# AdaLN transformer, two layers: modulation of transposed rows in ScalarE's copy, a reordered beginning, and gates applied by ScalarE

## The chip, the cores and the metric

The kernel runs on one core of a Trainium2 chip. The metric is the time of one execution on the device in microseconds, here the median of three runs.

## The reference, cut to what matters

Two layers work on x of 32 batches x 256 rows x 128 columns in float32. Each layer is modulated by six vectors per batch, made from a conditioning vector c (32 x 128):

```python
mod = (silu(c) @ wmod).reshape(32, 6, 1, 128)       # sa, ca, ga, sb, cb, gb
h = layernorm(x) * (1 + ca) + sa
x = x + ga * attention(h)                            # 16 heads of 8, causal
h = layernorm(x) * (1 + cb) + sb
x = x + gb * experts(h)                              # 8 experts, top 2
```

Layer 0 has attention with normalised q and k and scores capped by tanh, and experts with GELU; layer 1 has plain attention and experts of four products. The experts' output of a row is the sum of its two experts' rows, each times its gate. In the kernel the last step of layer 0, `x + gb * (g0 * y0 + g1 * y1)`, is done while attention of layer 1 runs.

## The kernel before, in words

Every engine has one program, written out by hand, and the engines wait for each other's semaphores. After a beginning (modulation, constants) come, for each layer, attention over the 32 batches, routing, and the experts over 71 tiles of 256 rows; a final stage adds the experts of layer 1 to x.

Attention is a software pipeline. `steps` (L286) runs a step for k = -4 to 38, and in each step an engine does `stage(n, work)` for batch k + n, in an order of its own (L585 GpSimd, L737 ScalarE, L1069 TensorE, L1475 VectorE, L370 SyncE). What the change touches, in the order of a batch's way:

- `front_loads` (L352): SyncE loads x of a batch (layer 0) or the row of gb of layer 0 (`modG`, layer 1), and `modF`, the rows sa and 1 + ca, copied to all 128 partitions.
- `gather_y` (L550) and `combine_y` (L560), layer 1: GpSimd gathers the two expert rows of each of 256 rows by four indirect DMAs into `yin`, multiplies them by the gates G (L567), adds them (L568), multiplies by gb (L569) and adds to x (L571).
- `step_roots` (L1290): VectorE takes means and variances of two batches (L1313, L1315), one for the norm before attention (`mvF`) and one for the norm behind it (`mvB`), and works out the inverse roots by three Newton rounds (L1249 to L1255), in layer 0 together with 64 mean squares of q and k.
- `front_norm` (L1319) writes (x - mean) * root to `hF` and `back_norm` (L1323) to `hB` (both L1286).
- `front` (L505): GpSimd multiplies `hF` by 1 + ca (L511) and adds sa (L512).
- `transposed_h` (L862): TensorE transposes `hF` into PSUM (L869); `copy_h` (L668): ScalarE copies it to `hT` (L671); `qkv_products` (L872).
- `mask` (L525): GpSimd zeroes what is above the diagonal (L531), after ScalarE's exponentials (L714, L717) and before TensorE's `values` (L983). `residual` (L534) adds attention's part to x (L538), `back` (L540) modulates `hB` (L545, L546).
- In layer 1 `four_groups` (L931) gives TensorE six groups of score products (L952, L956), each interleaved with a group for the row maxima (L963, L967, ended by L972), which VectorE reduces in `maxima` (L1363, L1369 and L1373). A group waits for the exponential of the group before it and for the maximum of the group before it.
- `copy_y` (L727, ScalarE) copies the transposed attention output (L730).

The order of ScalarE's work in a step of layer 1 (L757 to L769) matters here: exponential (0,0), copy_qa, copy_o, exponential (0,1), copy_h, exponential (0,2), copy_slots, copy_y, exponential (1,0), (1,1), copy_h2, exponential (1,2), copy_qm.

In the beginning VectorE waits for TensorE's products (L1230), works on the modulation (L1232 to L1242), then on constants (L1258 to L1277). SyncE stores the modulation to DRAM (L339), waits for it and for all constants, writes 1040 KB of empty rows to `x_dram` (L343) and only then loads x and `modF` (L355, L359).

Of the kernel before, what the change touches and what calls it, by code (L numbers as in the profile page):

```python
# [14 lines left out]
NB, S, D, H, HD = 32, 256, 128, 16, 8  # L15
P = 128
# [3 lines left out]
E = 8  # L20
# [86 lines left out]
def adaln_kernel(nc, x, c_t, wmod, wqkv, wo, router, gate_b, exp0, exp1, out):  # L107
# [5 lines left out]
    with ExitStack() as ctx:  # L113
# [30 lines left out]
        modF = [sb(f"modF{i}", [P, 2 * D]) for i in range(2)]  # L144
# [103 lines left out]
        for l in range(2):  # L248
# [4 lines left out]
            for name in own + ("roots_dve", "front_pool", "xn_ready", "h_ready", "hT_psum", "hT_ready", "qkv_psum",  # L253
# [16 lines left out]
        final_in = [(L[0]["front_in"][i], 16 * NB) for i in range(2)] + [(L[0]["modB_in"][i], 16 * (NB // 2)) for i in range(2)] + [  # L270
            (L[0]["scattered"][i], 16 * len(range(i, NJ, 4))) for i in range(4)]
        (gates_in, stored), H2_OUT = L[0]["h2_out"], 16 * (NB // 2)
        L[1]["y_in"] = [sem(f"y_in{i}") for i in range(2)]
# [53 lines left out]
        def _(sp):  # L327
# [9 lines left out]
            sp.wait_ge(setup_dve, 12)  # L337
# [112 lines left out]
        def _(pool):  # L450
# [51 lines left out]
            for l in range(2):  # L502
                q = L[l]

                def front(b):  # L505

                    pool.wait_ge(q["xn_ready"], b.index(2, 2))
                    pool.wait_ge(q["front_in"][b.parity], b.half * 32 + 32)
                    c = Chain(pool, q["front_pool"], 1, b.index)
                    for_all = hF[b.parity][:, :, :]  # L510
                    c.link(nc.gpsimd.tensor_tensor(for_all, for_all, modF[b.parity][:, D:2 * D].unsqueeze(1).to_broadcast([P, 2, D]), ALU.mult))  # L511
                    nc.gpsimd.tensor_tensor(for_all, for_all, modF[b.parity][:, 0:D].unsqueeze(1).to_broadcast([P, 2, D]),  # L512
                                            ALU.add).then_inc(q["h_ready"], 1)
                    c.end()

# [34 lines left out]
                def gather_y(b):  # L550

                    wait(pool, q["combined"], b.index(4, -4))
# [664 lines left out]
        def _(dve):  # L1217
# [43 lines left out]
            for v in (ms[:, :], mvF[:, :, :], mvB[:, :, :]):  # L1261
                link(V.memset(v, 1.0))
# [476 lines left out]
```

## Time and profile before

| | us |
|---|---|
| median of 3 runs (2202.21 to 2212.35) | 2206.02 |
| profiled execution, its own time | 2208.67 |
| profiled execution, span | 2206.6 |

| engine | busy us (share of the span) | instructions |
|---|---|---|
| TensorE | 1716.4 (78%) | 16473 |
| VectorE | 1322.9 (60%) | 3663 |
| ScalarE | 1016.1 (46%) | 1643 |
| GpSimd | 1209.6 (55%) | 1552 |

The span is the time from the first to the last instruction. ScalarE has five table loads in it, 1283 ns each. A busy share is an average over stages with different limits, so it has to be read stage by stage: the beginning ends at about 50 us, attention of layer 0 at 530, routing at 620, its experts at 955, the start of layer 1 at 1009, its attention at 1717, its routing at 1797, its experts at 2152. The granted clock is TensorE's, as a share of 2.4 GHz. In rows of a timeline the bracket at the end is the engine's idle time before the instruction and what ended it; "x8" is a number of merged instructions.

### The profile page before, as it was taken

What the parts mean: (1) busy time and instruction counts of PE and PEld (TensorE: products, weight loads), DVE (VectorE), ACT (ScalarE), POOL (GpSimd) and SP (SyncE); (2) the same over time, 40 slices, a digit from 0 to 9 for tenths busy, and PEclk for the clock granted to TensorE, in tenths of its full rate; (3) what the DMA queues carried; (4) which work ended last, traced back from release to release, by engine and by line L of the source; (5) the groups of instructions that cost most, each with busy time, mean ns of one, the idle gap of its engine ahead of it and who ended that gap; (6) DMA issues with size and microseconds to landing.
All of it is one profiled execution on the core that took longest, in us unless ns stands there. A gap on an engine that the chain in (4) does not pass through costs nothing. (4 is left out here: it accounts for less than half of the span.)

```text
span 2206.6 us, 47931 instructions
## 1 busy us (share of the span) xinstructions
PE 1716.4 (78%) x16473; PEld 1233.7 (56%) x16473; DVE 1322.9 (60%) x3663; ACT 1016.1 (46%) x1643; POOL 1209.6 (55%) x1552
## 2 busy tenths in 40 slices
PE   3777777775369999948888888888888639999990
PEld 1444444443148888824555555555555438888880
DVE  5788888886941212134677777777777423333337
ACT  1989888985442222203343444434444213333336
POOL 2555655653034444354678888888885533343340
PEclk6999999997569999968999999999999569999995
DMA  3111111110026666610011111111110066566657
GB/s 75 33 37 44 41 38 44 42 27 24 0 82 181 191 185 187 173 55 22 26 30 39 43 38 45 39 46 41 38 41 20 29 163 197 194 206 200 198 180 229
DMA packets 144343, 194.29 MB, mean 88 GB/s; under 512 B 18923, under 2 KB 117231, under 8 KB 144160
## 3 DMA queue, kind: packets, MB, share of 16 engines
q1 hardware_dynamic: 125792, 156.71, 22.8%
q0 software_dynamic: 17280, 34.64, 6.1%
q8 instruction: 110, 1.80, 0.3%
q10 hardware_dynamic: 1088, 0.53, 0.2%
q14 instruction: 73, 0.60, 0.1%
HBM read 154.88 MB, written 37.85 MB: 87 GB/s over the span
## 5 line engine op out<-in xcount | busy, mean ns | idle before, releaser
L531 POOL TENSOR_SCALAR_AFFINE_SELECT probs_all<-probs_all 128x512 f32<-128x512 f32 (+1 forms) x384 | 304.9, 799 | 238.6 <-ACT probs_all L714 118.9
L717 ACT ACTIVATE probs_all<-ps 128x1024 f32<-128x1024 f32 x192 | 196.5, 1024 | 258.2 <-PE ps L952 151.7
L1169 PE MATMUL ps<-xT,probs_all 128*128 128x256 f32 x1136 | 285.5, 395 | 38.4 <-issue 17.0
L651 POOL DMA_INDIRECT y_dram<-yo,ids x142 | 139.5, 982 | 228.9 <-issue 198.5
L1169 PEld LDWEIGHTS ps<-xT,probs_all 128*128 128x128 f32 x1136 | 208.6, 193 | 81.2 <-issue 34.7
L1640 DVE COPY xT<-ps 128x256 f32<-128x256 f32 x142 | 60.2, 424 | 315.2 <-PE ps L1157 315.2
L1193 PE MATMUL ps<-probs_all,tanh 128*128 128x128 f32 x1704 | 213.5, 275 | 1.8 <-DVE yo L1661 1.2
L1193 PEld LDWEIGHTS ps<-probs_all,tanh 128*128 128x128 f32 x1704 | 207.0, 192 | 6.0 <-issue 1.5
L1369 DVE TENSOR_REDUCE QKx<-ps 128x4 f32<-128x1024 f32 x128 | 156.8, 1225 | 76.6 <-PE ps L972 75.3
L714 ACT ACTIVATE probs_all<-tanh 128x1024 f32<-128x1024 f32 x192 | 198.4, 1072 | 0.0
L952 PE MATMUL ps<-QT,KT_all 32*128 32x256 f32 x1024 | 159.5, 429 | 48.7 <-ACT QT L699 24.8
L705 ACT ACTIVATE tanh<-ps 128x1024 f32<-128x1024 f32 x192 | 186.4, 1032 | 10.9 <-PE ps L903 10.9
L814 ACT ACTIVATE tanh<-ps 128x1024 f32<-128x1024 f32 x71 | 72.7, 1023 | 243.3 <-PE ps L1193 223.1
L631 POOL DMA_INDIRECT xg<-h_dram,idx x142 | 136.0, 958 | 79.2 <-POOL idx L627 55.8
L963 PE MATMUL ps<-KT_all,QTa 32*128 32x256 f32 x1024 | 157.6, 428 | 11.1 <-DVE QKx L1369 8.9
L556 POOL DMA_INDIRECT yin<-y_dram,slots x128 | 123.2, 962 | 64.8 <-issue 34.0
L996 PE MATMUL ps<-probs_all,Vx 128*32 128x256 f32 x2048 | 155.5, 398 | 2.5 <-POOL probs_all L531 2.3
L952 PEld LDWEIGHTS ps<-QT,KT_all 32*128 32x128 f32 x1024 | 104.3, 201 | 79.7 <-issue 55.1
L822 ACT ACTIVATE tanh<-ps,probs_all 128x256 f32<-128x256 f32 x142 | 59.5, 470 | 183.7 <-PE ps L1169 183.7
L1373 DVE TENSOR_REDUCE QKx<-ps 128x8 f32<-128x1024 f32 x64 | 78.4, 1225 | 107.1 <-PE ps L972 107.1
L1179 PE MATMUL ps<-oT,probs_all 128*128 128x256 f32 x568 | 134.4, 379 | 0.1
L1179 PEld LDWEIGHTS ps<-oT,probs_all 128*128 128x128 f32 x568 | 102.5, 190 | 11.3 <-issue 0.3
(276 smaller groups left out, 3697.0 us busy)
## 6 DMA issues: line engine op xcount, KB each, us to landing
probs_all<-exp SPq DMA_DIRECT2D x71, 707.0 KB, 4.2
probs_all<-exp SPq DMA_DIRECT2D x71, 512.0 KB, 4.2
modB<-mod_dram SPq DMA_DIRECT2D x64, 192.0 KB, 3.2
xg<-x_dram SPq DMA_DIRECT2D x71, 130.0 KB, 3.5
y_dram<-yo SPq DMA_DIRECT2D x71, 128.0 KB, 3.9
modF<-mod_dram SPq DMA_DIRECT2D x64, 128.0 KB, 3.6
probs_all<-y_dram SPq DMA_DIRECT2D x32, 256.0 KB, 3.9
X<-x SPq DMA_DIRECT2D x32, 128.0 KB, 2.8
```

What stands on the lines that cost most here:

```text
L531: nc.gpsimd.affine_select(out=v, in_=v, compare_op=ALU.is_ge, fill=0.0, base=0, pattern=[[0, v.shape[1]], [1, P]], channel_multiplier=-1). ...
L651: nc.gpsimd.indirect_dma_start(out=y_dram[1][:, :], out_offset=bass.IndirectOffsetOnAxis(ids[j % 8][:, s_:s_ + 1], 0), in_=yo[j % 4][:, s_ ...
L705: nc.scalar.activation(tanh[f][:, :], ps[:, 2 * f:2 * f + 2, :].rearrange("p a b -> p (a b)"), ACT.Tanh, scale=QK_SCALE / SOFTCAP).then_in ...
L714: nc.scalar.activation(dst, tanh[f][:, :], ACT.Exp, scale=SOFTCAP).then_inc(q["exp_done"][f], 1)
L717: nc.scalar.activation(dst, ps[:, 0:2, :].rearrange("p a b -> p (a b)"), ACT.Exp, scale=QK_SCALE).then_inc(q["exp_done"][f], 1)
L952: last = nc.tensor.matmul(ps[:, i, v * S:(v + 1) * S], KTf[b.parity][rows, 2 * kind + v, 0:P], QTm[b.parity][rows, kind * S:(kind + 1) * S ...
L963: nc.tensor.matmul(ps[:, 2 + i, v * S:(v + 1) * S], QTx[rows, kind_x * S + P:(kind_x + 1) * S], KTf[x.parity][rows, 2 * kind_x + v, :], st ...
L996: last = nc.tensor.matmul(o, v[:, 0, :], probs[f][:, first:first + S], start=f == 0 and kind == 0, stop=False)
L1169: last = nc.tensor.matmul(o[:, f * ST:(f + 1) * ST], we[j.slot(4)][:, f * P:(f + 1) * P], xT[j.phase % 2][:, :], start=True, stop=True)
L1179: last = nc.tensor.matmul(ps[:, 6, g * ST:(g + 1) * ST], we[j.slot(4)][:, at:at + P], hz[j.phase % 2][:, f * ST:(f + 1) * ST], start=f == ...
L1193: last = nc.tensor.matmul(ps[:, bank, s_ * P:(s_ + 1) * P], hid[j.phase % 2][:, h0 + f * ST + s_ * P:h0 + f * ST + (s_ + 1) * P], we[j.slo ...
L1369: ins = V.reduce_max(QKs[:, b.parity, 1, 0, 8 * kind + 4 * half:8 * kind + 4 * half + 4, HD], ps[:, 2:4, :].rearrange("p r (v n) -> p (r v ...
```

## The change

- TensorE makes sa and ca of both layers also in transposed form, one column per batch (`modT`, 128 partitions x 2 layers x 2 x 32). `copy_h` becomes `Identity` with 1 + ca as scale and sa as bias, one value a partition. `front`, its semaphore and the loads of `modF` go. TensorE's transposition waits for `front_norm` itself.
- In the beginning VectorE does the constants first, then `modT`, then the modulation; SyncE loads x of batches 0 and 1 at once; the store of empty rows moves behind attention of layer 0; VectorE leaves out the first, empty `step_roots`.
- In layer 1 ScalarE multiplies the gathered rows by their gates (`gate_y`, four instructions, after `copy_y` and before exponential (1,0)); GpSimd's product (L567) goes, and `combine_y` waits for `y_gated`.

```diff
-        modF = [sb(f"modF{i}", [P, 2 * D]) for i in range(2)]
+        modT = sb("modT", [P, 2, 2, NB])
...
+            for i in range(2):
+                load_x(Batch(0, i))
             for l in range(2):
+                sp.wait_ge(setup_dve, 22 + 6 * l + 6)
                 sp.dma_start(mod_dram[l * NB:(l + 1) * NB, :], probs[1][0:NB, l * 768:(l + 1) * 768]).then_inc(mod_in, 16)
             sp.wait_ge(mod_in, 64)
             sp.wait_ge(setup_dma, 64)
-            sp.wait_ge(setup_dve, 27)
-            sp.dma_start(x_dram[E * REGION:ROWS, :].rearrange("(n p) c -> p n c", p=P),
-                         tail[:, :].unsqueeze(1).to_broadcast([P, E * TB, D + 2])).then_inc(tail_in, 16)
...
                 def front_loads(b):
-                    wait(sp, q["h_ready"], b.index(1, -1))
                     if l == 0:
-                        sp.dma_start(Xt[:, ds(b.index(S), S)].rearrange("p (t c) -> p t c", t=2),
-                                     x[ds(b.index(S), S), :].rearrange("(t p) c -> p t c", p=P)).then_inc(q["front_in"][b.parity], 16)
+                        if b.half > 0:
+                            wait(sp, q["xn_ready"], b.index(2, -2))
+                            load_x(b)
                     else:
+                        wait(sp, q["combined"], b.index(3, -3))
                         sp.dma_start(modG[b.parity][:, :], rows(0, b, 5 * D, D)).then_inc(q["front_in"][b.parity], 16)
-                    sp.dma_start(modF[b.parity][:, :], rows(l, b, 0, 2 * D)).then_inc(q["front_in"][b.parity], 16)
...
                 if l == 0:
+                    sp.wait_ge(setup_dve, 15)
+                    sp.dma_start(x_dram[E * REGION:ROWS, :].rearrange("(n p) c -> p n c", p=P),
+                                 tail[:, :].unsqueeze(1).to_broadcast([P, E * TB, D + 2])).then_inc(tail_in, 16)
...
-                def front(b):
-
-                    pool.wait_ge(q["xn_ready"], b.index(2, 2))
-                    pool.wait_ge(q["front_in"][b.parity], b.half * 32 + 32)
-                    c = Chain(pool, q["front_pool"], 1, b.index)
-                    for_all = hF[b.parity][:, :, :]
-                    c.link(nc.gpsimd.tensor_tensor(for_all, for_all, modF[b.parity][:, D:2 * D].unsqueeze(1).to_broadcast([P, 2, D]), ALU.mult))
-                    nc.gpsimd.tensor_tensor(for_all, for_all, modF[b.parity][:, 0:D].unsqueeze(1).to_broadcast([P, 2, D]),
-                                            ALU.add).then_inc(q["h_ready"], 1)
-                    c.end()
...
-                    pool.wait_ge(q["y_in"][b.parity], b.half * 64 + 64)
-                    pool.wait_ge(q["front_in"][b.parity], b.half * 32 + 32)
-                    c = Chain(pool, q["combined"], 4, b.index)
+                    pool.wait_ge(q["y_gated"], b.index(4, 4))
+                    pool.wait_ge(q["front_in"][b.parity], b.half * 16 + 16)
+                    c = Chain(pool, q["combined"], 3, b.index)
                     both = yin[b.parity][:, :, :, :]
-                    gates = G[0][:, :].rearrange("p (k t) -> p k t", k=2)[:, :, ds(b.index(2), 2)]
-                    c.link(nc.gpsimd.tensor_tensor(both, both, gates.unsqueeze(3).to_broadcast([P, 2, 2, D]), ALU.mult))
...
-                    nc.scalar.activation(hT[:, :, :], ps[:, 4, 0:S].rearrange("p (t c) -> p t c", t=2), ACT.Copy).then_inc(q["hT_ready"], 1)
+                    nc.scalar.activation(hT[:, :, :], ps[:, 4, 0:S].rearrange("p (t c) -> p t c", t=2), ACT.Identity,
+                                         scale=modT[:, l, 1, b.index():b.index() + 1], bias=modT[:, l, 0, b.index():b.index() + 1]).then_inc(q["hT_ready"], 1)
...
+                def gate_y(b):
+
+                    act.wait_ge(q["y_in"][b.parity], b.half * 64 + 64)
+                    for k in range(2):
+                        for t in range(2):
+                            v, at = yin[b.parity][:, k, t, :], b.index(2, k * NT + t)
+                            nc.scalar.activation(v, v, ACT.Copy, scale=G[0][:, at:at + 1]).then_inc(q["y_gated"], 1)
...
                         stage(-1, copy_y)
+                        stage(4, gate_y)
                         stage(0, exponential, 1, 0)
...
             for l in range(2):
+                for part in range(2):
+                    last = nc.tensor.matmul(ps[:, 4, (2 * l + part) * NB:(2 * l + part + 1) * NB],
+                                            probs[0][:, l * 768 + part * D:l * 768 + (part + 1) * D],
+                                            tanh[1][:, l * NB:(l + 1) * NB], start=True, stop=True)
+            last.then_inc(setup_pe, 1)
...
                 def transposed_h(b):
-                    pe.wait_ge(q["h_ready"], b.index(1, 1))
+                    pe.wait_ge(q["xn_ready"], b.index(2, 2))
...
+            dve.wait_ge(setup_pe, 1)
+            by_part = ps[:, 4, 0:4 * NB].rearrange("p (l s b) -> p l s b", l=2, s=2)
+            link(V.tensor_copy(modT[:, :, 0, :], by_part[:, :, 0, :]))
+            link(V.tensor_scalar(modT[:, :, 1, :], by_part[:, :, 1, :], 1.0, None, ALU.add))
...
-                    if b.index() >= NB + 2:
+                    if b.index() < -3 or b.index() >= NB + 2:
                         return
```

## Rows read from the trace of the kernel before

**Rows 1.** Stretches: us, PE, PEld, DVE, ACT, POOL busy (instructions), PEclk, DMA share, GB/s.
```profile
50.00:530.00 480.00, 370.02 (x4888) 230.55 (x4884) 408.83 (x1098) 429.27 (x567) 276.65 (x372) 0.96 0.13 38
530.00:620.00 90.00, 35.76 (x132) 18.77 (x132) 79.84 (x318) 36.47 (x115) 3.40 (x5) 0.50 0.01 3
...
1009.40:1716.80 707.40, 607.69 (x7402) 388.53 (x7402) 513.74 (x1298) 294.91 (x428) 550.42 (x682) 0.97 0.13 37
```

**Rows 2.** Timeline of the beginning: start us, us, engine, line, operation.
```profile
7.53 0.29 POOL L483 TENSOR_SCALAR_AFFINE_SELECT before<-before 128x128 bf16<-128x128 bf16 x1
...
11.18 1.93 DVE L1232 COPY probs_all<-ps 32x768 f32<-32x768 f32 x2 [11.18 <-PE ps L857]
...
16.83 0.35 DVE L1258 CAST iota_f<-iota_i 128x357 f32<-128x357 int32 x1
...
21.07 0.07 DVE L1277 MEMSET hot<- 128x12 uint32 x1
...
29.07 0.49 DVE L1313 BATCH_NORM_STATS2 stF<-X 128x6 f32<-128x128 f32 x2 [4.31 <-DMA modF<-mod_dram]
...
34.17 0.72 POOL L511 TENSOR_TENSOR hF<-hF,modF 128x256 f32<-128x256 f32 x1 [23.49 <-DVE hF L1286]
...
35.84 0.66 PE L869 MATMUL ps<-identf,hF 128*128 128x128 f32 x2 [24.69 <-POOL hF L512]
```

**Rows 3.** ScalarE's line 730 from 125 to 500 us: durations, first and last start; waits.
```profile
L730 ACT ACTIVATE yT<-ps x25: 383/383/386, 131.8 to 491.9; 128x256 f32<-128x256 f32 x25
...
  PE ps L1017: 31.4, 21
```

**Rows 4.** Line 1286 (both normalisations) from 100 to 480 us: min, median, max ns.
```profile
L1286 DVE TENSOR_SCALAR hF<-X,mvF,roots x52: 336/340/348, 100.2 to 476.5; 128x128 f32<-128x128 f32 x52
L1286 DVE TENSOR_SCALAR hB<-X,mvB,roots x52: 854/871/893, 100.9 to 477.7; 128x128 f32<-128x128 f32 x52
```

**Rows 5.** Timeline of a period of layer 0, VectorE and GpSimd.
```profile
270.19 0.68 DVE L1332 TENSOR_TENSOR qk<-qkv 128x512 f32<-128x512 f32 x1
...
273.92 1.09 DVE L1249 TENSOR_SCALAR roots<-ms 128x64 f32<-128x64 f32 x1
...
269.48 0.63 POOL L531 TENSOR_SCALAR_AFFINE_SELECT probs_all<-probs_all 128x512 f32<-128x512 f32 x1 [0.30 <-ACT probs_all L714]
270.35 1.11 POOL L538 TENSOR_TENSOR X<-X,attn 128x256 f32<-128x256 f32 x1 [0.24 <-DVE attn L1396]
...
272.82 2.13 POOL L531 TENSOR_SCALAR_AFFINE_SELECT probs_all<-probs_all 128x1024 f32<-128x1024 f32 x2
```

**Rows 6.** Timeline of a period of layer 1, ScalarE, GpSimd and TensorE.
```profile
1452.28 0.39 ACT L730 ACTIVATE yT<-ps 128x256 f32<-128x256 f32 x1
1452.83 1.02 ACT L717 ACTIVATE probs_all<-ps 128x1024 f32<-128x1024 f32 x1 [0.17 <-PE ps L952]
...
1449.76 0.94 POOL L556 DMA_INDIRECT yin<-y_dram,slots  x1 [0.30 <-issue]
...
1454.49 0.48 PE L952 MATMUL ps<-QT,KT_all 32*128 32x256 f32 x2 [0.20 <-DVE QKx L1369]
```

**Rows 7.** ScalarE's operations: line 822, and line 843 in the last chain.
```profile
L822 ACT ACTIVATE tanh<-ps,probs_all x142: 465/470/474, 1801.7 to 2147.0; 128x256 f32<-128x256 f32 x142
...
2165.15 32.83 ACT probs_all L843 x112
```

**Rows 8.** Stretches of one period each in layer 1, columns as in rows 1.
```profile
1395.20:1418.90 23.70, 20.78 (x245) 13.38 (x244) 19.62 (x45) 9.66 (x14) 20.47 (x26) 0.93 0.15 44
...
1442.00:1464.40 22.40, 19.25 (x244) 12.47 (x244) 17.97 (x45) 9.56 (x15) 19.01 (x24) 1.00 0.13 38
```

**Rows 9.** First gather of layer 1 and its first reader; a scatter's time to landing.
```profile
955.31 0.94 POOL L556 DMA_INDIRECT yin<-y_dram,slots  x1 [0.30 <-issue]
957.82 1.04 POOL L567 TENSOR_TENSOR yin<-yin,G 128x512 f32<-128x512 f32 x1 [1.57 <-DMA yin<-y_dram,slots]
...
y_dram<-yo,ids POOLq DMA_INDIRECT x142, 3.4
```

More of the change, by code:

```diff
@@ L252, in adaln_kernel @@
                     "up_act", "z_ready", "mid_psum", "s_ready", "ids_ready", "ranking", "ranked", "tops_ready"))[l]
-            for name in own + ("roots_dve", "front_pool", "xn_ready", "h_ready", "hT_psum", "hT_ready", "qkv_psum",
+            for name in own + ("roots_dve", "xn_ready", "hT_psum", "hT_ready", "qkv_psum",
                                "qkv_ready", "qk_ready", "v_ready", "o_ready", "ot_psum", "y_ready", "yT_psum", "yT_ready", "proj_psum",
@@ L269, in adaln_kernel @@
         L[1]["rows_out"], tail_in = L[1]["h2_out"], sem("tail_in")
-        final_in = [(L[0]["front_in"][i], 16 * NB) for i in range(2)] + [(L[0]["modB_in"][i], 16 * (NB // 2)) for i in range(2)] + [
+        final_in = [(L[0]["front_in"][i], 16 * (NB // 2)) for i in range(2)] + [(L[0]["modB_in"][i], 16 * (NB // 2)) for i in range(2)] + [
             (L[0]["scattered"][i], 16 * len(range(i, NJ, 4))) for i in range(4)]
         (gates_in, stored), H2_OUT = L[0]["h2_out"], 16 * (NB // 2)
+        L[1]["y_gated"] = sem("y_gated")
         L[1]["y_in"] = [sem(f"y_in{i}") for i in range(2)]
@@ L550, in gather_y @@
                 def gather_y(b):
-                    wait(pool, q["combined"], b.index(4, -4))
+                    wait(pool, q["combined"], b.index(3, -3))
                     passed(pool, pool_passed)
@@ L591, in step @@
                         stage(1, values)
-                        stage(3, front)
                         stage(0, mask, 0, 1)
@@ L600, in step @@
                         stage(0, mask, 0, 1)
-                        stage(3, front)
                         stage(0, mask, 0, 2)
@@ L853, in _ @@
             for l in range(2):
+                for part in range(2):
[3 more added lines that the diff above has]
+            last.then_inc(setup_pe, 1)
+            for l in range(2):
                 sc = tanh[1][:, l * NB:(l + 1) * NB]
@@ L1277, in _, with rsqrt @@
             link(V.memset(hot[0][:, :, 0, :], 0.0))
+            dve.wait_ge(setup_pe, 1)
+            by_part = ps[:, 4, 0:4 * NB].rearrange("p (l s b) -> p l s b", l=2, s=2)
+            link(V.tensor_copy(modT[:, :, 0, :], by_part[:, :, 0, :]))
+            link(V.tensor_scalar(modT[:, :, 1, :], by_part[:, :, 1, :], 1.0, None, ALU.add))
+            for l in range(2):
+                dve.wait_ge(setup_pe, l + 2)
+                link(V.tensor_copy(probs[1][0:NB, l * 768:(l + 1) * 768],
+                                   ps[0:NB, 2 * l:2 * l + 2, :].rearrange("p a b -> p (a b)")[:, 0:768]))
+                sc = m[:, l, 1:5:3, :]
+                link(V.tensor_scalar(sc, sc, 1.0, None, ALU.add))
+                g = m[:, l, 2:6:3, :]
+                sign = tmp[:, l, :, :]
+                link(V.tensor_scalar(sign, g, 0.0, 2.0, ALU.is_ge, ALU.mult))
+                link(V.tensor_scalar(sign, sign, 1.0, None, ALU.subtract))
+                link(V.scalar_tensor_tensor(g, g, -1.0, g, ALU.mult, ALU.max))
+                link(V.scalar_tensor_tensor(g, g, 0.25, sign, ALU.max, ALU.mult))
+            def rsqrt(c, *sources):
+                n = 4 + 64 * (len(sources) > 2)
+                r, v, i0, a = [roots[:, i, 0:n] for i in range(4)]
+                c.link(*[V.tensor_scalar(roots[:, 1, at:at + w], src, k, eps, ALU.mult, ALU.add) for src, k, eps, at, w in sources])
+                c.link(V.tensor_scalar(i0.bitcast(i32), v.bitcast(i32), 1, None, ALU.arith_shift_right))
+                c.link(V.tensor_scalar(r.bitcast(i32), i0.bitcast(i32), -1.0, float(MAGIC), ALU.mult, ALU.add))
+                for _ in range(3):
+                    c.link(V.tensor_tensor(a, r, r, ALU.mult))
+                    c.link(V.scalar_tensor_tensor(a, a, -0.5, v, ALU.mult, ALU.mult))
+                    c.link(V.scalar_tensor_tensor(r, a, 1.5, r, ALU.add, ALU.mult))
             assert n >= 27
@@ L1299, in step_roots @@
                         return
-                    c = chain["r"] = Chain(dve, q["roots_dve"], ROOTS[l], lambda steps_, n_: b.index(steps_, 4 * steps_ + n_))
+                    c = chain["r"] = Chain(dve, q["roots_dve"], ROOTS[l], lambda steps_, n_: b.index(steps_, 3 * steps_ + n_))
                     norms = []
```

35 lines of the change are left out of this document (8 added, 27 removed).

## The prediction, made before the change was run

> **What bounds the kernel now.** I read the stretches first, to see which engine fills each stage. In the first attention stage ScalarE is busy 89% and VectorE 85% of the time, in the second TensorE 86%, GpSimd 78%, ScalarE 42% [rows 1]. Busy shares don't say who is late, so I then read one period of each stage as a timeline, and the waits.
>
> The beginning is a chain on VectorE. It waits for the modulation products until 11.18, spends 5.6 us on them, 4.3 us on constants, and then sits idle until 29.07, because rows of x and their modulation rows are asked for only when all this is stored. The first normalised rows (34.1) then pass two GpSimd operations before TensorE turns them at 35.84 [rows 2].
>
> In attention of layer 0 a period is 15.0 us (24 of them between 131.8 and 491.9), and ScalarE stands still in it once, before the copy of y: 31.4 us in 21 waits, 1.5 each [rows 3]. Behind that wait is VectorE, which has almost no gap. Some of its time is not work: the second normalisation (hB) takes 0.87 us an operation, the first one (hF), of the same shape, 0.34. All 52 of each are like that [rows 4]. The hB pair starts when GpSimd starts on hF, and a root operation on 128x64 takes 1.09 us while GpSimd runs two masks [rows 5]. VectorE is held until the GpSimd operation ends.
>
> In attention of layer 1 GpSimd looks like the bound: 20.5 us busy in a period of 23.7, without the gaps between its gathers [rows 8]. But hardly anybody waits for it. What repeats is a ring: a group of score products, ScalarE's exponential beside VectorE's maximum, the next group. TensorE's fifth group starts at 1454.49, released by VectorE's maximum; the exponential that it needs too ran from 1452.83 to 1453.85 and leaves about 0.5 us of slack [rows 6].
>
> **The change, part by part.** *Beginning.* VectorE starts with the constants when GpSimd's mask is done (7.8), needs 4.3, then two small copies of the transposed modulation (0.3 us each; nearest rows below and above are a root operation of 0.2 and a 0.96 us copy), then 5.6: done at 18.4. x for batches 0 and 1 is loaded long before. The step of roots with nothing in it is skipped. Statistics begin at 18.4 for 29.07: 10.65. The four extra small matmuls go first on TensorE, about 1.4 us, and VectorE comes for the rest only at 12.8, so they cost nothing. TensorE takes hF directly, 1.7 less (34.17 to 35.84), of which VectorE's second batch, next in its queue, lets through some 1.1. Together **-11.7**. The ends are -10 and -13. On SP's queue the store of empty rows moves behind attention of layer 0, to a stretch in which DMA is busy 1% [rows 1]; its cover is the routing, and without it it would cost its own 8 us. SP's later x loads wait for xn_ready, a step earlier than they are needed. Half of the per-batch modulation loads go, which nothing waited for after the start.
>
> *Front off GpSimd, layer 0.* Two GpSimd operations of 0.75 us go in each step. They were off the path by themselves; what can count is the 2 x 0.53 = 1.07 us by which they hold VectorE [rows 4]. Upper end: all of it in the 27 steps that have both normalisations, 28.9. Lower end: follow the row order. VectorE would reach the product of rows (270.19) at about 269.2, ahead of the mask that starts at 269.48, and now it is the mask that is held, to about 270.5. The residual after it starts no earlier than today (270.35) but runs 0.7 instead of 1.11, so statistics start 0.3 earlier at most. GpSimd's next pair of masks (272.82, 2.13 us) moves only 0.1, since its own chain of residual and modulation is ahead of it, and holds the roots until it ends [rows 5]. That leaves 0.1 a step. I take 0.3, one more root operation slipping in between two masks, nearer to the lower end because the masks follow ScalarE's clock and not VectorE's: **-8.1** (0.3 x 27). A loss is excluded by nothing but ScalarE: its copy of h now has a scale and a bias by pointer. A copy takes 383 ns, an operation of the same 128x256 with one pointer 470 [rows 3, 7], so two add about 0.18 us, inside the wait of 1.5; without that cover it would be 5 us.
>
> The Trainium skill (SBUF — State Buffer, "Who interferes with whom") says that a VectorE operation in a two-port mode, or with two SBUF inputs, and a GpSimd operation exclude each other for a whole instruction, whichever came second. The 0.87 beside 0.34 agrees. By that rule alone one would book the whole 28.9 and the sum would be the first rival's.
>
> *Gates on ScalarE, layer 1.* GpSimd loses one operation of 128x512 and two of 128x256, some 2.6 us of its period. It was rarely waited for; I book -1 for the periods in which its lateness shows. ScalarE gets four operations of 128x128 with a pointer, spaced 0.293 us (112 in 32.83) [rows 7], put after the copy of y and before the fourth exponential, and the wait for the gathered rows with them. Queued behind it are the exponentials of the second half, the copy of h2 and the copy of Q. Copy of y can be followed at 1452.58; four operations later it is 1453.75, the exponential ends at 1454.77 instead of 1453.85, and TensorE starts at about 1454.92 instead of 1454.49: 0.43 a step [rows 6], and everything after it in the ring shifts. Some periods have TensorE's clock for a part at its lower level, 1.2 instead of 2.4 GHz (granted 0.93; 23.7 us instead of 22.4; 9 of the 22 periods read [rows 8]); TensorE did the same work in the periods before they fell as in those before they didn't. There TensorE is later and a step costs 0.07. For 28 gated steps: 17 x 0.43 + 11 x 0.07 = **+8.1**. The wait for rows adds nothing if they land within 2.82 us of the start of the last gather (1449.76 to 1452.58). At the start of layer 1, alone, that took 2.51 (955.31 to 957.82) [rows 9]. There three serial steps grow by 0.2 each: **+0.6**.
>
> The longer copy of h comes here before a wait for scores and costs nothing. Experts and the final stage are untouched.
>
> **Sum:** -11.7 - 8.1 - 1 + 8.1 + 0.6 = -12.1 us. The profiled execution took 2208.67 (span 2206.6), 2.65 above the median of 2206.02; taken off the median this is **2194**.
>
> **The rivals.** *All of the held time comes back* (0.23). For: every one of the 52 hB operations is long, and ScalarE has 1.5 us free. Against: the masks. -11.7 - 28.9 + 7.7 gives 2173.
>
> *Nothing comes back in layer 0* (0.20): another GpSimd operation holds VectorE instead. -11.7 + 7.7 gives 2202.
>
> *Rows land late* (0.10), the slower side. ScalarE works in order, so with rows missing at the gates it stands still with three exponentials behind it, which GpSimd never did to anybody. For: a scatter from GpSimd lands 3.4 us after its issue in the median [rows 9], 0.58 beyond the limit. Then a step costs 1.01, 28 steps 28.3, and with nothing from layer 0 the sum is -11.7 + 0.6 + 28.3 = +17: 2223. It decides from a landing of 3.2 us on, where the cost of 28 steps passes 22 us. Against: in this part of the period little else moves, and GpSimd, relieved, issues the gathers earlier.
>
> *More periods at the lower clock* (0.04). If the other 17 gated periods fall too, each is 1.3 longer less 0.36 that the gates then don't cost: +16, 2210. The count may also fall; both lie in the range.
>
> *Identity isn't in the loaded table* (0.01): two table loads of 1.28 (the five of the page) a batch, 64 batches, +164, 2358. Against it: 142 Identity operations beside Silu without a load of their own [rows 7]. The Trainium skill (ScalarE: Activation LUTs, "Table sets: the hidden batching unit") counts identity among the functions of every set, which agrees.
>
> **How the numbers follow.** The forecast has 0.42, with a range of its own of 2187 to 2202. What a measurement of this kernel can tell from no change is about 0.5%, 11 us: faster is below 2195, slower above 2217. The forecast lies on that edge, so I split it 0.23 faster, 0.19 same. With the first rival (0.23), and the second (0.02 and 0.18), the clock (0.04 same), late rows (0.10) and tables (0.01) it makes 0.48 faster, 0.41 same, 0.11 slower. The range from 2168 to 2214 holds the first two rivals, the clock, and both ends of layer 0; it leaves out late rows and tables.
>
> **What would show it.** Statistics of batch 0 begin near 18.4 and TensorE's first h near 23.5. In layer 0 hB takes 0.34 an operation; then the period tells the cases apart: 14.7 is mine, 14.0 all of it, 15.0 nothing, and the wait before the copy of y shrinks with it. In layer 1 the fourth exponential follows the gates with no gap, the fifth group is released by ScalarE and no longer by VectorE, and full-clock periods are about 22.8. A wait for DMA before the gates beyond the first steps would mean late rows. I am wrong if the beginning gives less than 10, or if layer 1 gets shorter.

## The result, and the profile after

The changed kernel takes 2178.26 us in the median (2174.76 to 2183.51, 4 runs), the kernel before 2208.43 beside it (2202.21 to 2212.35, 4 runs): ratio 0.9868, 95% interval 0.9836 to 0.99. The profiled execution took 2178.59 with a span of 2176.5: 30.1 us less than before, where -12.1 was forecast. In a later series, beside eleven executions of the kernel before, it was 25.3 us (`after_again`, 2178.79 and 2204.07). Ratios here and below leave out executions in a slower state of the chip; only front_late had such, two of its six, the profiled one among them.

To see where, I cut each span at four instructions that both kernels have: ScalarE's first and last copy of y (`copy_y`) in layer 0, and its first and last copy of Q (`copy_qm`) in layer 1. All in us:

| part of the span | before | after | difference | forecast |
|---|---|---|---|---|
| start to the first copy of y | 73.75 | 62.05 | -11.7 | -11.7 |
| to the last copy of y (31 periods of layer 0) | 457.64 | 438.37 | -19.3 | -8.1 |
| to the first copy of Q in layer 1 | 478.01 | 478.99 | +1.0 | +0.6 |
| to the last copy of Q (31 periods of layer 1) | 707.36 | 705.78 | -1.6 | +7.1 |
| to the end | 489.84 | 491.31 | +1.5 | 0 |

Each column of times is one profile, and profiles of the same code differ. Over the fourteen profiles of this document the third part, of which only the start of layer 1 differs in code, runs from 475.8 to 480.4, and the last, which is the same in all, from 478.4 to 491.3. Attention of layer 1, with unchanged code, takes 702.3 to 707.4 in four of them, and the one of the kernel before is the longest. So -11.7 and -19.3 are clear, while +1.0, -1.6 and +1.5 can't be told from no change.

The beginning, as a timeline of the kernel after:

```profile
18.27 0.41 DVE L1276 SCALAR_TENSOR_TENSOR probs_all<-probs_all 32x256 f32<-32x256 f32 x1
18.86 0.49 DVE L1326 BATCH_NORM_STATS2 stF<-X 128x6 f32<-128x128 f32 x2 [0.18 <-DVE probs_all L1276]
...
23.73 0.66 PE L879 MATMUL ps<-identf,hF 128*128 128x128 f32 x2 [10.24 <-DVE hF L1299]
...
24.43 0.56 ACT L663 ACTIVATE hT<-ps,modT 128x256 f32<-128x256 f32 x1 [18.17 <-PE ps L879]
```

The statistics follow VectorE's own last modulation step with no wait for a transfer (18.86, forecast 18.4, before 29.07), and TensorE takes hF straight from VectorE (23.73, forecast 23.5; [rows 2]). The copy of h takes 0.56 with its two pointers, 0.18 more than a copy of its size with none [rows 3]. The Trainium skill (ScalarE: Activation LUTs, "What ACT_TABLE_LOAD costs") has about 93 ns for each such operand: two would be 0.19, and the trace agrees.

Layer 0: both normalisations from 100 to 450 us (min, median, max ns), and what ended ScalarE's idle time before the copy of y from 115 to 470:

```profile
L1299 DVE TENSOR_SCALAR hF<-X,mvF,roots x50: 336/340/345, 102.2 to 446.2; 128x128 f32<-128x128 f32 x50
L1299 DVE TENSOR_SCALAR hB<-X,mvB,roots x50: 340/345/347, 102.8 to 446.8; 128x128 f32<-128x128 f32 x50
```

```profile
L731 ACT ACTIVATE yT<-ps x25: 383/383/385, 117.5 to 461.0; 128x256 f32<-128x256 f32 x25
...
  PE ps L1027: 20.0, 25
```

hB has fallen from 0.87 to 0.34 us [rows 4], and ScalarE's wait from 1.5 to 0.8 each [rows 3]. A period is 14.32 us where most were 15.12. Sixteen periods of each kernel in one row (us; PE, PEld, DVE, ACT, POOL busy, granted clock, DMA share, GB/s), first before, then after:

```profile
161.75:402.13 240.38, 185.53 (x2468) 116.37 (x2468) 211.66 (x561) 215.35 (x288) 141.82 (x193) 0.98 0.14 41
```

```profile
146.21:375.32 229.11, 185.70 (x2468) 113.02 (x2468) 191.11 (x561) 216.13 (x288) 122.02 (x160) 1.00 0.12 34
```

With the same 561 instructions VectorE is busy 11.94 us a period instead of 13.23: 1.28 less, which is not only the 1.07 of hB. ScalarE's 13.5 didn't move.

Layer 1, one period of the kernel after, ScalarE and TensorE:

```profile
1401.55 0.39 ACT L731 ACTIVATE yT<-ps 128x256 f32<-128x256 f32 x1
1401.82 1.28 ACT L700 ACTIVATE yin<-yin,G 128x128 f32<-128x128 f32 x4
1402.99 1.02 ACT L718 ACTIVATE probs_all<-ps 128x1024 f32<-128x1024 f32 x1
...
1404.06 0.48 PE L962 MATMUL ps<-QT,KT_all 32*128 32x256 f32 x2 [0.49 <-ACT probs_all L718]
```

```profile
1391.09:1413.75 22.66, 19.07 (x238) 12.22 (x238) 15.63 (x45) 10.74 (x19) 16.84 (x22) 1.00 0.13 37
```

The exponential follows the four gates with no gap, and ScalarE now releases the fifth group, where VectorE's maximum did [rows 6]. The price is there: a period at the full clock takes 22.66, before 22.36. But of the 2nd to 28th period of layer 1 only 2 have a granted clock below 1.00; before, 10 had, and those take 23.0 to 23.7 [rows 8]. From 1000 to 1650 us ScalarE waits for a transfer before the gates only twice, 0.8 us in all, so late rows are out.

### The profile page after: what moved, and what is told of

It is laid out like the page before. It is cut to its first block and busy times, and to the rows that moved or that the text cites. A ratio compares the mean times of both kernels' runs of the same rounds, so it can differ in the third digit from the quotient of the medians.

```text
span 2176.5 us, 47757 instructions
## 1 busy us (share of the span) xinstructions
PE 1702.1 (78%) x16481; PEld 1220.0 (56%) x16481; DVE 1278.3 (59%) x3638; ACT 1056.3 (49%) x1771; POOL 1088.1 (50%) x1392
## 5 line engine op out<-in xcount | busy, mean ns | idle before, releaser
L527 POOL TENSOR_SCALAR_AFFINE_SELECT probs_all<-probs_all 128x512 f32<-128x512 f32 (+1 forms) x384 | 316.7, 832 | 378.2 <-ACT probs_all L715 220.6
L962 PE MATMUL ps<-QT,KT_all 32*128 32x256 f32 x1024 | 152.3, 413 | 59.2 <-ACT probs_all L718 31.6
L973 PE MATMUL ps<-KT_all,QTa 32*128 32x256 f32 x1024 | 151.1, 414 | 10.9 <-DVE QKx L1382 5.8
L962 PEld LDWEIGHTS ps<-QT,KT_all 32*128 32x128 f32 x1024 | 99.0, 192 | 88.5 <-ACT probs_all L718 47.5
```

Of the source, the lines that this page charges most:

```text
L527: nc.gpsimd.affine_select(out=v, in_=v, compare_op=ALU.is_ge, fill=0.0, base=0, pattern=[[0, v.shape[1]], [1, P]], channel_multiplier=-1). ...
L962: last = nc.tensor.matmul(ps[:, i, v * S:(v + 1) * S], KTf[b.parity][rows, 2 * kind + v, 0:P], QTm[b.parity][rows, kind * S:(kind + 1) * S ...
L973: nc.tensor.matmul(ps[:, 2 + i, v * S:(v + 1) * S], QTx[rows, kind_x * S + P:(kind_x + 1) * S], KTf[x.parity][rows, 2 * kind_x + v, :], st ...
```

## The experiments

Each was run beside the kernel before. "First y", "layer 0" and "layer 1" are the first, second and fourth part of the table above; "lowered" counts the periods with a granted clock below 1.00 among the 2nd to 28th of layer 1, "full" is the median of the others. The parts and the counts come from one profile each.

| kernel | median us | ratio (95%) | first y | layer 0 (typical period) | layer 1 | full | lowered |
|---|---|---|---|---|---|---|---|
| before | 2200.02 to 2208.43 | 1 | 73.75 | 457.64 (15.12) | 707.36 | 22.36 | 10 |
| after | 2178.26 | 0.9868 (0.9836 to 0.99) | 62.05 | 438.37 (14.32) | 705.78 | 22.66 | 2 |
| swap_norms | 2198.26 | 0.9969 (0.9949 to 0.9988) | 74.14 | 450.48 (14.78) | 704.26 | 22.35 | 8 |
| idle_front | 2194.79 | 0.9963 (0.9947 to 0.9979) | 62.28 | 453.25 (14.96) | 704.52 | 22.65 | 2 |
| gates_on_gpsimd | 2183.07 | 0.9903 (0.9878 to 0.9928) | 61.99 | 438.58 (14.33) | 714.63 | 22.36 | 8 |
| gates_later | 2171.95 | 0.9851 (0.9824 to 0.9878) | 61.54 | 439.36 (14.33) | 702.02 | 22.51 | 4 |
| begin_only | 2194.56 | 0.9969 (0.9951 to 0.9988) | 67.36 | 461.34 (15.13) | 702.30 | 22.36 | 7 |
| gate_only | 2210.27 | 1.0043 (1.0025 to 1.0062) | 72.22 | 459.71 (15.12) | 710.06 | 22.65 | 7 |
| residual_first | 2162.16 | 0.9827 (0.9803 to 0.9851) | 61.61 | 426.72 (13.80) | 705.69 | 22.66 | 2 |
| front_late | 2250.48 | 1.0179 (1.013 to 1.0227) | 73.80 | 513.25 (17.06) | 703.15 | 22.36 | 6 |
| after_again | 2178.79 | 0.9874 (0.9842 to 0.9907) | 61.21 | 440.12 (14.33) | 705.85 | 22.66 | 2 |
| combined | 2163.2 | 0.9804 (0.9769 to 0.9839) | 61.97 | 425.50 (13.79) | 701.16 | 22.52 | 3 |
| gates_last | 2263.6 | 1.0252 (1.0216 to 1.0288) | 62.01 | 426.01 (13.80) | 807.24 | | all |
| idle_front_l1 | 2173.23 | 0.9869 (0.9839 to 0.9899) | 62.39 | 438.40 (14.32) | 708.64 | 22.66 | 5 |

**swap_norms**: the kernel before, with the two normalisations in the other order.

```diff
-                        stage(3, front_norm)
                         stage(-2, back_norm)
+                        stage(3, front_norm)
```

> Kernel before, with VectorE doing the second normalisation (hB) ahead of the first (hF) in layer 0, so that GpSimd's two operations on hF start only when both are done; nothing else is changed. Theory A (VectorE was held by these two operations): hB falls from 0.87 to 0.34 us an operation, the period of layer 0 from 15.1 to about 14.3, the total by 18 to 21 us, ratio to before 0.991. Theory B (the gain of layer 0 came from hF going straight to TensorE, or from the loads left out): the period stays at 15.1 and the ratio is 1.000.

```profile
L1286 DVE TENSOR_SCALAR hB<-X,mvB,roots x52: 336/340/346, 100.5 to 470.3; 128x128 f32<-128x128 f32 x52
L1286 DVE TENSOR_SCALAR hF<-X,mvF,roots x52: 340/345/348, 101.1 to 470.9; 128x128 f32<-128x128 f32 x52
```

Nothing is left out and no work is moved off an engine, yet the second normalisation takes 0.34: what made it slow was only that GpSimd's product ran beside it. Theory A has hB right and the period wrong: it is 14.78 for 14.3, so 0.34 of the 0.80 a period came. Its timeline shows what is left, VectorE and GpSimd:

```profile
260.23 0.63 POOL L531 TENSOR_SCALAR_AFFINE_SELECT probs_all<-probs_all 128x512 f32<-128x512 f32 x1 [0.80 <-ACT probs_all L714]
260.81 0.85 POOL L522 COPY Vx<-qkv 128x256 f32<-128x256 f32 x1
264.43 0.73 POOL L511 TENSOR_TENSOR hF<-hF,modF 128x256 f32<-128x256 f32 x1 [2.77 <-DVE hF L1286]
...
253.75 0.49 DVE L1313 BATCH_NORM_STATS2 stF<-X 128x6 f32<-128x128 f32 x2 [0.71 <-POOL X L538]
260.33 1.07 DVE L1340 TENSOR_TENSOR qk<-qkv,roots 128x512 f32<-128x512 f32 x1
...
266.19 0.92 DVE L1332 TENSOR_TENSOR qk<-qkv 128x512 f32<-128x512 f32 x1
```

VectorE's product of q, k and the roots (0.69 alone, 1.07 here) still meets GpSimd's mask (1,0), and then holds GpSimd's copy of V (0.39 alone, 0.85 here). The masks behind the front meet the product for the mean squares (0.68 alone, 0.92 here). And the statistics (shown from the period before) now wait 0.71 us for the residual, where they waited 0.17 for VectorE's own product before.

**idle_front**: the changed kernel, with two GpSimd products of the front's size, on tiles that nobody reads, where the front stood in layer 0.

```diff
+                    for i in range(2):
+                        nc.gpsimd.tensor_tensor(idle_a[:, :, :], idle_a[:, :, :], idle_m[:, :].unsqueeze(1).to_broadcast([P, 2, D]),
+                                                ALU.mult).then_inc(idle_sem, 1)
...
                         stage(1, values)
+                        stage(3, idle_front)
```

> Kernel after, with two GpSimd products on tiles that nobody reads, in the place and at the time of the two operations on hF; TensorE still takes hF directly and nothing is loaded for them. Theory A: hB is again 0.87 us, the period of layer 0 is 15.1 instead of 14.3, the total some 20 us above the kernel after, ratio to before about 0.995. Theory B: period 14.3, ratio 0.987 as after.

```profile
L1313 DVE TENSOR_SCALAR hB<-X,mvB,roots x52: 338/860/892, 104.2 to 474.4; 128x128 f32<-128x128 f32 x52
```

hB is slow again (0.86), the period goes back to 14.96, and 14.9 of the 19.3 us of layer 0 are lost. No data pass between these products and anything else, so it is GpSimd's being busy beside VectorE that costs these, not the data's way. Theory A had 15.1; the other 0.16 a period isn't accounted for.

**gates_on_gpsimd**: the changed kernel with `gate_y` gone and GpSimd's product of 128x512 back in `combine_y`, so the change without its third part.

```diff
-                    pool.wait_ge(q["y_gated"], b.index(4, 4))
+                    pool.wait_ge(q["y_in"][b.parity], b.half * 64 + 64)
...
+                    c.link(nc.gpsimd.tensor_tensor(both, both, gates.unsqueeze(3).to_broadcast([P, 2, 2, D]), ALU.mult))
...
-                        stage(4, gate_y)
```

> Kernel after, with the product with the gates back on GpSimd (one operation of 128x512) and none on ScalarE. If the four operations on ScalarE are what lengthened the full-clock periods of layer 1, these fall from 22.65 to 22.1 to 22.4. Theory C (the number of periods with a lowered clock, 10 of 31 before and 3 or 4 after, hangs on the length of the period): they come back, and the total stays within 5 us of after. Theory D (their number fell because GpSimd had less to do, or by chance): they stay few, and the total is 8 us below after, ratio to before 0.983.

Full-clock periods are back at 22.36, as reckoned, but layer 1 is 8.9 us longer. Six of its periods take 25.0 to 25.3. The rows that make one long, VectorE, GpSimd and TensorE, and the stretches of a normal and of a long period:

```profile
1237.49 2.66 DVE L1434 TENSOR_TENSOR tanh<-LG 128x256 f32<-128x256 f32 x1
1240.08 0.94 DVE L1435 TENSOR_TENSOR tanh<-LG 128x256 f32<-128x256 f32 x1
1240.94 1.21 DVE L1383 TENSOR_REDUCE QKx<-ps 128x4 f32<-128x1024 f32 x1
...
1238.46 0.40 POOL L518 COPY Vx<-qkv 128x256 f32<-128x256 f32 x1
1238.83 1.03 POOL L563 TENSOR_TENSOR yin<-yin,G 128x512 f32<-128x512 f32 x1
...
1242.30 0.50 PE L963 MATMUL ps<-QT,KT_all 32*128 32x256 f32 x2 [1.89 <-DVE QKx L1383]
```

```profile
1390.33:1412.69 22.36, 19.06 (x238) 12.28 (x238) 15.58 (x45) 9.71 (x14) 17.83 (x23) 1.00 0.13 38
1228.05:1253.08 25.03, 20.70 (x245) 13.10 (x244) 20.29 (x45) 9.71 (x14) 18.30 (x23) 0.93 0.12 34
1228.05:1242.30 14.25, 10.67 (x123) 6.96 (x123) 13.09 (x36) 7.28 (x11) 11.22 (x14) 1.00 0.11 31
1242.30:1246.10 3.80, 3.80 (x36) 2.10 (x36) 2.82 (x6) 1.02 (x1) 2.80 (x6) 0.55 0.05 17
```

The same comparison in the kernel after:

```profile
1241.20 1.64 DVE L1433 TENSOR_TENSOR tanh<-LG 128x256 f32<-128x256 f32 x1
```

Where GpSimd has no front, its masks, its copy of V and the product with the gates run without a pause from 1236.8 to 1239.9. VectorE's comparison of the logits starts beside the second mask and ends only at 1240.15, behind the product. In the kernel after it is held too, behind the mask and the copy, but for 1 us less (1.64); where nothing stands beside it, it takes 0.42. The maximum behind it is late, and TensorE stands still for 1.89 us. The granted clock was 1.00 up to there and 0.55 in the next 3.8 us; in all six long periods it falls within 0.5 us of the end of such a wait. So with the front gone, taking the gates off GpSimd is worth 8.9 us here. Theory C's count came true (8), but six of the eight are these.

**gates_later**: the changed kernel with the gates behind exponential (1,0).

```diff
-                        stage(4, gate_y)
                         stage(0, exponential, 1, 0)
+                        stage(4, gate_y)
```

> Kernel after, with ScalarE's four gate operations behind exponential (1,0), in a gap of 1.3 to 1.9 us before exponential (1,1), instead of ahead of it. If the 0.3 us a period is the delay of exponential (1,0), full-clock periods fall to 22.4 or less and the fifth group of score products is again released by VectorE's maximum; total 8 us below after, ratio to before 0.983. If theory C holds, more periods with a lowered clock take that back and the ratio is 0.985 to 0.99.

Layer 1 is 3.8 us shorter than after. The fifth group is again released by VectorE's maximum, but the full-clock periods lose only half of their 0.30, and four are lowered instead of two.

**begin_only**: the kernel before with the beginning's order alone (constants first, x loaded first, the store of empty rows moved behind attention of layer 0, the empty step of the roots left out).

```diff
-            sp.wait_ge(setup_dve, 12)
+            for i in range(2):
+                load_x(Batch(0, i))
...
-                    if b.index() >= NB + 2:
+                    if b.index() < -3 or b.index() >= NB + 2:
```

> The kernel before with its beginning alone reordered (VectorE's constants ahead of the modulation, rows of x loaded first, the wait of the first matmuls moved, no steps of the roots below -3); the rows are still shifted and scaled by GpSimd, and the gates still are GpSimd's. If the parts of the change add up: ScalarE's first copy of yT at 62 us in place of 73.75 (-11.7), a step of layer 0 still 15.1 us in the middle, layer 1 still with 8 to 12 periods at a lowered clock; total 2192, ratio 0.9945. If the beginning's gain instead needs the transposed modulation (TensorE's first transposition waits for GpSimd's two products on hF and for two loads more): first copy at 63.5 to 65, ratio 0.9955.

```profile
17.68 0.41 DVE L1269 SCALAR_TENSOR_TENSOR probs_all<-probs_all 32x256 f32<-32x256 f32 x1
22.94 0.48 DVE L1319 BATCH_NORM_STATS2 stF<-X 128x6 f32<-128x128 f32 x2 [4.85 <-DMA modF<-mod_dram]
```

```profile
29.47 0.66 PE L875 MATMUL ps<-identf,hF 128*128 128x128 f32 x2 [18.17 <-POOL hF L518]
```

Both theories missed: -6.4 instead of -11.7 or -9 to -10. The statistics wait 4.85 us for `modF`, whose way leads over the modulation stored in DRAM. They don't read it, but x and `modF` are counted on one semaphore. The reordering opens 6 us; the other 5 came with the transposed modulation, which takes both the loads and GpSimd's two products out of the start. How much a semaphore of its own for x would have given wasn't run.

**gate_only**: the kernel before with the gates alone moved to ScalarE, ahead of exponential (1,0).

```diff
+                        stage(4, gate_y)
                         stage(0, exponential, 1, 0)
```

> The kernel before with the gates alone moved: four scalings of ScalarE behind the copy of yT in a step of layer 1, ahead of the exponential (1,0); one product of GpSimd less. Theory C (the longer period keeps TensorE's granted clock up): full-clock periods 22.66 us, at most 4 of 27 at a lowered clock, layer 1 from the first to the last copy of QTm 704 to 707 against 707.4 before: a total within 3 us of the kernel before, ratio 0.9985 to 1.001. Rival (the fewer lowered periods of the changed kernel come from GpSimd's front leaving layer 1, not from the gates): 22.66 a period and still 8 or more lowered, layer 1 at 713 to 716: ratio 1.003. In both layer 0 is as before (15.1 a step).

Alone, this part costs: in the medians 10.3 us against the kernel before beside it (ratio 1.0043). Layer 1 takes 710.06, which is 2.7 to 7.8 us more than the four profiles with its code unchanged (707.36, 704.26, 702.30, 703.15). The periods are 22.65, yet 7 are lowered. The theory that the longer period keeps the clock up is refuted.

**residual_first**: the changed kernel with GpSimd's residual ahead of the mask (1,1) in layer 0.

```diff
-                        stage(0, mask, 1, 1)
                         stage(-1, residual)
+                        stage(0, mask, 1, 1)
```

> The changed kernel with GpSimd's residual put ahead of the mask (1,1) in a step of layer 0, instead of behind it. In the trace of the changed kernel the residual starts 1.1 us after VectorE's attn, because the mask stands ahead, and VectorE then waits 0.71 for it before the statistics. If that wait lies on the path that sets a step of layer 0: statistics 0.7 earlier against y, period 13.6 to 13.9 in place of 14.3, layer 0 10 to 20 us shorter, total 2160 to 2168, ratio to the kernel before 0.980. If ScalarE's and TensorE's chain (yT waited for 0.81 a step) sets it: 14.3 stays, or grows by up to 0.3 as TensorE waits for the later mask; total 2178 to 2188, ratio 0.987 to 0.991.

The statistics in the kernel after, and here:

```profile
264.96 0.49 DVE L1326 BATCH_NORM_STATS2 stF<-X 128x6 f32<-128x128 f32 x2 [0.71 <-POOL X L534]
```

```profile
259.84 0.49 DVE L1326 BATCH_NORM_STATS2 stF<-X 128x6 f32<-128x128 f32 x2 [0.17 <-DVE ms L1347]
```

```profile
145.24:366.59 221.35, 184.60 (x2468) 112.21 (x2469) 191.98 (x561) 216.31 (x289) 118.88 (x160) 1.00 0.13 35
```

That wait lay on the path: a period is 13.80, layer 0 11.7 us shorter than after. VectorE's work didn't change (12.00 busy a period), only its wait went. ScalarE is busy 13.52 of 13.83 us now, so little is left in layer 0 without taking work off it.

**front_late**: swap_norms, with GpSimd's front behind its `back`, at the end of its step.

```diff
-                        stage(3, front)
                         stage(0, mask, 0, 1)
...
                         stage(-2, back)
+                        stage(3, front)
```

> The kernel before with back_norm ahead of front_norm in VectorE's step of layer 0 (as in swap_norms, where hB was 340 ns and a step 14.78), and GpSimd's two products on hF put behind its back, at the step's end, instead of between values and the masks. Neither norm is held by GpSimd's products on hF, and masks (0,1), (1,1), residual and back no longer queue behind them. Theory A' (0.35 of the 0.8 us a step came from the held norm, the rest from what queues behind GpSimd's front: slots product held 1.07 by values, product for ms 0.91 and residual late): step 14.3 to 14.5, layer 0 at 440 to 445, total 2186 to 2190, ratio 0.991 to 0.994. Rival (the masks pushed back by 1.45 now hold or starve others, GpSimd's time itself counts): step 14.8 or more, layer 0 450 or more, total 2197 or more, ratio 0.997 to 1.0.

Theory A' missed. The rival has the direction, but a period is 17.06 where it said 14.8 or more, and even the shortest execution (2221.11) is longer than any of the kernel before beside it. The longest waits of these engines (us in total, times, longest) from 125 to 480 us:

```profile
DVE rec L1385 <- PE ps L1010: 56.0, 21, 2.7
ACT qkv L687 <- PE ps L878: 47.2, 42, 2.1
PEld ps L869 <- POOL hF L512: 29.3, 21, 1.4
PE ps L869 <- POOL hF L512: 27.4, 21, 1.3
```

The front now ends after TensorE wants to transpose hF. TensorE waits up to 1.3 us there, ScalarE up to 2.1 behind it, in order, and the granted clock from 125 to 480 us is 0.80, so part of the length is the clock's. It says nothing on how much the queue behind the front costs, which was its question.

**after_again**, **combined**, **gates_last**: the changed kernel itself; with the orders of residual_first and gates_later together; and the latter with the gates behind exponential (1,1) too.

```diff
                         stage(0, exponential, 1, 0)
                         stage(0, exponential, 1, 1)
+                        stage(4, gate_y)
```

> The changed kernel itself, beside the next two on one chip, with a profile of its own. First copy of yT at 61 to 62, step of layer 0 14.32, layer 0 437 to 440, full-clock periods of layer 1 22.66; ratio 0.984 to 0.990. Theory C (the number of falls of TensorE's clock in layer 1 belongs to this arrangement, not to chance of one profile): 1 to 3 of 27 periods at a lowered clock again. If it is chance: 5 or more.

> The changed kernel with both orders that measured shorter: the residual ahead of the mask (1,1) in layer 0, and the gates behind exponential (1,0) in layer 1. If the two add: step of layer 0 13.8, layer 0 427, full-clock periods 22.36 to 22.51 with 3 to 5 lowered, layer 1 702; about 15 us below the changed kernel, ratio to before 0.977 to 0.981. If the later gates only trade periods against falls of the clock (net nothing): as residual_first, ratio 0.981 to 0.985.

> As combined, but with the gates behind exponential (1,1) too. In the trace of gates_later GpSimd waits 2.5 us for ScalarE's last scaling; by this order 3.5 to 4.9 more, and VectorE's statistics, GpSimd's masks (1,0) and (1,1) and back stand behind it. If GpSimd's lateness then sets the period: full-clock periods 23.5 or more, layer 1 720 or more, ratio 0.985 or more. If layer 1 has room there: 22.36 a period, and as many falls as without gates on ScalarE (7 or more): layer 1 at 702 to 705, ratio as combined.

The changed kernel repeats itself to 0.3 us in span, with 2 lowered periods again. The two orders add in the parts of the span (425.5 and 701.2), but the median, 2163.2, isn't below residual_first's 2162.16, measured on another chip; their intervals overlap, so which of the two is faster stays open. Both beat the changed kernel: none of their executions takes more than 2170.41, and none of its ten takes less than 2174.76. gates_last is far worse:

```profile
1408.31 0.73 POOL L562 TENSOR_TENSOR ycomb<-yin 128x256 f32<-128x256 f32 x1 [4.98 <-ACT yin L700]
```

GpSimd stands still 4.98 us for the last gate, and the mask (1,0), `back` and the mask (1,1) queue behind it. TensorE waits for the mask up to 2.1 us, and a period takes 25 to 28 us (28 of the 31), at a granted clock of 0.75 to 0.93.

**idle_front_l1**: the changed kernel with the two unread products in layer 1 instead of layer 0.

```diff
                         stage(0, mask, 0, 1)
+                        stage(3, idle_front)
                         stage(0, mask, 0, 2)
```

> The changed kernel with two GpSimd products (128x256) on tiles that nobody reads in each step of layer 1, at the place where its front stood; layer 0 untouched (14.32 a step). So far the kernels with both the gates on ScalarE and no front on GpSimd in layer 1 show 1 or 2 falls of TensorE's clock among the 27 periods in the middle, the others (front alone off, gates alone moved, neither) 7 to 10, although TensorE's own idle places are the same in gate_only and in the changed kernel. If GpSimd's operations in layer 1 are what brings the falls back: 6 or more lowered periods, full-clock ones 22.66, layer 1 at 710 to 713, total 2183 to 2187, ratio 0.989 to 0.991. If they are not (chance, or where hF is written): 1 to 3 lowered, layer 1 705 to 707, ratio 0.985 to 0.989.

Five lowered periods (six if the 3rd to 29th are counted) and 708.6: between the two expectations, nearer to the first, and the ratio, 0.9869, is the changed kernel's own. It settles nothing.

## Why the prediction was right in part, and where it failed

*Beginning*: right, and begin_only shows that it is a joint gain of two parts of the change. That it agrees to 0.1 us is luck: the statistics came 10.2 earlier for 10.65, and with the old beginning the first copy of y lies between 72.22 and 74.14 in four profiles.

*Front off GpSimd, layer 0*: this is the step that failed. The mechanism was right and the term mis-sized: 0.3 us a step was taken, 0.8 measured (15.12 to 14.32), -19.3 in place of -8.1. The walk along the rows stopped at GpSimd's pair of masks (2.13 us). Measured from VectorE's product y, the root operation held by them ends 0.29 earlier than before, where 0.1 was worked out. Of the 1.07 of hB, 0.54 went into a longer wait for the residual (0.71 for 0.17) and 0.22 into a longer hold of the first root operation (0.96 for 0.74). Behind the pair I allowed for one root operation that slips in between two masks, and 0.3 in all. In the trace of before, three more operations are held there, 0.68, 0.60 and 0.78 where they take 0.23, 0.23 and 0.69. After, one is. That made up 0.51 a period, more than the first part. In the kernel after, these are the masks (0,0) and (1,0):

```profile
256.09 0.63 POOL L527 TENSOR_SCALAR_AFFINE_SELECT probs_all<-probs_all 128x512 f32<-128x512 f32 x1 [2.03 <-ACT probs_all L715]
257.52 1.03 POOL L527 TENSOR_SCALAR_AFFINE_SELECT probs_all<-probs_all 128x512 f32<-128x512 f32 x1 [0.80 <-ACT probs_all L715]
...
256.19 0.62 DVE L1287 TENSOR_TENSOR roots<-roots 128x68 f32<-128x68 f32 x1
...
257.36 0.69 DVE L1353 TENSOR_TENSOR qk<-qkv,roots 128x512 f32<-128x512 f32 x1
```

The second mask (1.03 for 0.63) is now the one that waits, because VectorE's product started first. swap_norms and idle_front show the cause by two ways: the hold alone moves a period by 0.3 to 0.6, whoever does the work. The first rival, all of it coming back, asked for a period of 14.0 and 28.9 us; two thirds of that came, and by another way than the rival's, since only 0.29 of the 1.07 came through directly. Most of the rest went into the wait for the residual, which residual_first takes away. The price for the kernel came only from following both orders through the whole period. The rule on the port that VectorE and GpSimd share (the Trainium skill, SBUF — State Buffer, "Who interferes with whom") is that the one that starts first has it for a whole instruction and the other is blocked; the pairs shown here for layer 0 agree, in both directions.

*Gates on ScalarE, layer 1*: this term failed too. The ring, the new releaser and the direction of the price were right, its size somewhat high (0.30 a full-clock period for 0.43). The exponential came as late as worked out; TensorE starts 0.05 us after it ends, where I had taken 0.15. What failed is the account over the stage, +7.1. The profiles say -1.6, which as said can't be told from zero: kernels with layer 1 as before take 702.3 to 707.4, those with it as after 704.5 to 705.9. So neither did the +7.1 come, nor is it shown that layer 1 got shorter, by which I had said I would be wrong. Two things were missing. The front's leaving layer 1 was booked at nothing and GpSimd's lateness at -1, but without the front and with the gates on GpSimd the stage is 714.63, so the move is worth 8.9 there; alone, on the kernel before, it costs 2.7 to 7.8. And the lowered periods are 2, where the four profiles with layer 1 as before have 10, 8, 7 and 6; I had held that they could fall, but put no term in the sum for it.

*Start of layer 1*: +1.0 for +0.6, within what such profiles differ by. *Rows late*: no, two waits of 0.8 us in all.

**Open.** What decides how many periods fall to the lower clock. The 2 is no chance of one profile (four profiles, of three kernels with the gates ahead of exponential (1,0) and GpSimd without front in layer 1, show 2 each). The gates' move alone doesn't give it (7). The front's leaving alone shows 8, but six of these stand behind the long waits of TensorE, and 2 are left. In gate_only and after, TensorE's idle places in a full-clock period are the same to 0.02 us, so its pattern in one period doesn't tell. All kernels with GpSimd's front or the idle products in layer 1 have 5 to 10, so its load there may be part of it; that isn't shown.

## What to carry to other kernels

When an engine that shares a port is relieved, walk the whole period for every pair that overlaps, not only the longest held operation: here half of the gain lay in three short ones further on. Then look for the next wait in the queue, and try the order first: exchanging two lines took 0.3 us a period off the kernel before and 0.5 off the changed one, where moving the work took 0.8. Parts of a change can be worth more together than apart (the gates' move costs layer 1 at least 2.7 us alone and gains 8.9 with the front gone), so an ablation that takes one part away and one that adds it alone answer different questions. And profile unchanged code more than once before you read a difference of 2 us from two profiles.

## What the runs showed of the hardware

A hold goes both ways and is decided by who starts first: the same GpSimd mask takes 0.63 or 1.03 us, and the same VectorE comparison 0.42 or 2.66. In the latter case (gates_on_gpsimd) VectorE didn't get in between three GpSimd operations that followed each other without a pause, which is more than the one instruction of the rule cited above. And TensorE's clock in a stage with the same work for it fell to its lower level in 2 to 10 of 27 periods; outside the long periods of gates_on_gpsimd and gates_last, each such period is some 0.7 to 1.4 us longer than one at the full clock.
